# Attention and a binary network on one core: the order of TensorE's work and its PSUM banks laid out by a plan with rough clocks

### What is the reference?

```python
xn = _layernorm(x)
q, k, v = split(xn @ w_qkv + b_qkv)              # 16 heads of 16
scores = einsum('bhid,bhjd->bhij', q, k) / 4
scores = where(j >= i, scores, -inf)
s = einsum('bhij,bhjd->bhid', softmax(scores), v) @ w_out + b_out
h = concatenate([xn, -xn]) @ sign(k0)            # 512 -> 1024
h = relu(s0 * h) * 2
h = relu(s1 * (h @ sign(k1))) * 2                # 1024 -> 1024
h = s2 * (h @ sign(k2))                          # 1024 -> 256
out = x + s * silu(h)
```

### What was edited?

The sorted list and the queue of banks are replaced by a class that builds list and banks in one go. It holds a rough clock for each engine and, for each of the seven banks, the time at which its reader will have let go of it. At each point it chooses what TensorE does next from its kind of work so far ("R": scores and maxima, "F": network, "V": values), the banks that are or will soon be free, how far the network is behind its share, and how many steps of probabilities wait. It goes on with R while a pair's second bank is free within 0.25 us, with F for at least 12 matmuls where the network has enough to do, and takes R up again with five banks free out of F and four out of V. A bank is the one that its reader leaves first. The arithmetic, the tile shapes, the buffers and the waits that each use needs are the same; the number of probability slots (4) and of banks (7) is as before. Loads, masks, stores and the output's steps keep their places by step number.

```diff
+FINISH = 9
...
-def banks_of(order):
...
-            if use not in out:
-                bank = free.pop(0)
-                counts[kind] += 1
-                out[use] = (bank, *last.get(bank, (None, 0)))
-                last[bank] = (kind, counts[kind])
-            if what != "F" or arg[8]:
-                free.append(out[use][0])
-    return out
...
+class Plan:
...
+    STREAM = 2400.0
+    ENTER = {"R": 0.207, "F": 0.207, "V": 0.12}
+    SEEN, FREED = 0.28, 0.18
+    EXP, MAX, MASKED_MAX = (1430.0, 0.119), (960.0, 0.065), (960.0, 0.2)
+
+
+
+    ENOUGH = {"F": 5, "V": 4}
+    STRETCH, SLACK = 12, 40
+    STAY, SOON = 0.25, 0.6
+    WAITING = 3
+
+    AHEAD = 2
...
+    def reads(self, engine, ready, rate, columns):
+        start = max(self.clock[engine], ready + self.SEEN)
+        self.clock[engine] = start + rate[1] + columns / rate[0]
+        return self.clock[engine] + self.FREED
+
+    def take(self, key, kind):
+
+        bank = min(range(BANKS), key=lambda n: self.release[n])
+        self.clock["PE"] = max(self.clock["PE"], self.release[bank])
+        self.release[bank] = float("inf")
+        self.counts[kind] += 1
+        self.banks[key] = (bank, *self.last.get(bank, (None, 0)))
+        self.last[bank] = (kind, self.counts[kind])
+        return bank
+
+    def enter(self, mode):
+        if self.mode != mode:
+            self.clock["PE"] += self.ENTER[mode]
+            self.mode = mode
...
+    def whole_array(self):
+
+        while self.turns and self.turns[0][2] <= self.clock["PE"]:
+            n, c, _ = self.turns.pop(0)
+            self.end_span()
+            at = self.emit("negmax", n, c)
+            bank = self.take((at, 0), "ring")
+            self.clock["PE"] += 0.08
+            self.release[bank] = self.reads("DVE", self.clock["PE"], self.MAX, 400)
+            self.rows_at[n, c] = self.release[bank] + 4.5
+        while self.due:
+            self.end_span()
+            event = self.due.pop(0)
+            at = self.emit(*event)
+            bank = self.take((at, 0), "ring")
+            self.clock["PE"] += 1.73 if event[0] == "project" else 0.6
+            self.release[bank] = self.reads("DVE", self.clock["PE"], self.MAX, 600)
+            self.clock["DVE"] += 0.7
...
+    def network_behind(self):
+
+        total = sum(use[3] for use in self.uses)
+        lead = 28 * 11
+        if self.scores == 0:
+            return lead * min(1.0, self.maxima / (4 * LEAD)) - self.matmuls
+        return lead + (total - lead) * min(1.0, self.scores / 2 / (TOTAL - FINISH)) - self.matmuls
+
+    def network_from(self):
+
+        if self.use == len(self.uses):
+            return float("inf")
+        if self.done > 0:
+            return 0.0
+        kind, k, q, _ = self.uses[self.use]
+        start = min(self.release)
+        if kind != "L0" and q == 0:
+            start = max(start, self.split_at[self.needed[kind, k] - 1])
+        return start
+
+    def scores_from(self):
+        t = self.scores // 2
+        if t == TOTAL or t >= self.products + P_SLOTS:
+            return float("inf")
+        g, s = divmod(t, STEPS)
+        return self.rows_at.get((g, self.steps[s][0]), float("inf"))
+
+    def maxima_from(self):
+        if self.maxima == GROUPS * len(self.units):
+            return float("inf")
+        t = self.scores // 2 + self.AHEAD if self.scores else float("inf")
+        return 0.0 if max_step(self.maxima // 2) <= t else float("inf")
+
+    def products_from(self):
+        t = self.products
+        return self.probs_at[t] if t < self.scores // 2 else float("inf")
...
+    def take_scores(self):
+        t, pair = divmod(self.scores, 2)
+        g, s = divmod(t, STEPS)
+        c, kb, cols, _, _ = self.steps[s]
+        at = self.emit("S", g, s, pair)
+        taken = [self.take((at, half), "exp") for half in range(HALVES)]
+        self.clock["PE"] += cols / self.STREAM
+        for bank in taken:
+            self.release[bank] = self.reads("ACT", self.clock["PE"], self.EXP, cols)
+        self.scores += 1
...
+    def choose(self):
+        now = self.clock["PE"]
+        rows = min(self.scores_from(), self.maxima_from()) <= now
+        pair = sorted(self.release)[1]
+        behind = self.network_behind()
+
+        late = behind > 0 and self.scores // 2 > TOTAL - STEPS
+        network = self.network_from() <= now and behind > -self.SLACK
+        products = self.products_from() <= now
+        waiting = self.scores // 2 - self.products
+        if self.mode == "R":
+            self.begun = self.matmuls
+            if rows and pair <= now + self.STAY:
+                return "R"
+            if products and (waiting >= self.WAITING and not late or not network):
+                return "V"
+            return "F" if network else "V" if products else None
+        free = sum(at <= now + self.SOON for at in self.release)
+        if self.mode == "F":
+            if network and (self.matmuls - self.begun < self.STRETCH or late):
+                return "F"
+            if rows and free >= self.ENOUGH["F"]:
+                return "R"
+            if products and waiting >= self.WAITING:
+                return "V"
+            if network:
+                return "F"
+        elif rows and free >= self.ENOUGH["V"]:
+            return "R"
+        if products:
+            return "V"
+        if network:
+            self.begun = self.matmuls
+            return "F"
+        return "R" if rows and pair <= now + 0.4 else None
+
+    def wait(self):
+
+        now = self.clock["PE"]
+        pair = sorted(self.release)[1]
+        coming = [max(at, pair) for at in (self.scores_from(), self.maxima_from())]
+        coming += [self.products_from(), self.network_from()] + [at for _, _, at in self.turns]
+        if self.network_behind() <= -self.SLACK:
+            coming[3] = float("inf")
+        coming = [at for at in coming if now < at < float("inf")]
+        if coming:
+            self.clock["PE"] = min(coming) + 0.001
+        else:
+            self.SLACK += 8
+        self.end_span()
+        self.whole_array()
+
+    def made(self):
+        self.beside(-LEAD)
+        while self.scores < 2 * TOTAL or self.products < TOTAL or self.use < len(self.uses):
+            self.beside(self.step())
+            kind = self.choose()
+            if kind is None:
+                self.wait()
+                continue
+            if kind != "F":
+                self.end_span()
+            self.enter(kind)
+            if kind == "R":
+                scores = self.scores_from() <= self.clock["PE"]
+                if scores and self.maxima_from() <= self.clock["PE"]:
+                    ahead = max_step(self.maxima // 2) - self.scores // 2
+                    scores = ahead >= self.AHEAD or ahead > -2 and self.clock["ACT"] <= self.clock["DVE"]
+                if scores:
+                    self.take_scores()
+                else:
+                    self.take_maxima()
+            elif kind == "V":
+                self.take_products()
+            else:
+                self.whole_array()
+                self.take_network(2)
+        self.end_span()
+        self.beside(float("inf"))
+        self.whole_array()
+        return self.out, self.banks
...
-    order = in_order()
-    banks = banks_of(order)
+    order, banks = Plan().made()
```

More of the change, by code:

```diff
@@ L524 @@
 STEPS = len(main_steps())
+TOTAL = GROUPS * STEPS
 def max_step(j):
@@ L534, in max_step, with pieces_in_order, network_uses, side_events @@
     return j - M_LEAD
-def attention_events():
-    steps, units = main_steps(), max_units()
-    out = []
-    for n in range(GROUPS):
[L542 to L559, removed]
+def pieces_in_order():
+    per = PPC * CPB
+    last = [PPC * c + k for c in reversed(range(NCHUNK - CPB, NCHUNK)) for k in range(PPC)]
+    return list(range(PIECES - per)) + last
+def network_uses():
+    out = []
+    for k in range(PIECES):
+        if k == 0:
+            out += [("L0", 0, q, 8) for q in range(USES)]
+        out += [("L1", k, q, 32) for q in range(USES)]
+        if k + 1 < PIECES:
+            out += [("L0", k + 1, q, 8) for q in range(USES)]
+        out.append(("L2", k, 0, 32))
+    return out
+COMBINE = (("fetch", 0), ("fetch_heads", 0), ("bias", 2), ("invert", 3), ("spread", 5), ("scale", 7), ("project", 10))
+COMBINE_LATE = (("fetch", 0), ("fetch_heads", 0), ("bias", 1), ("invert", 2), ("spread", 3), ("scale", 4),
+                ("project", 6))
+COMBINE_LAST = COMBINE_LATE[:-1] + (("project", 5),)
+def side_events():
+    out = [(-LEAD - 1, 3.7, "split_x", 0), (-LEAD - 1, 3.8, "load_bias"), (-LEAD - 1, 3.9, "stored"),
+           (4, 1.5, "spread_bias"), (8, 1.0, "fold_bias")]
+    for n in range(GROUPS):
         for at, c, what in ((-32, 3, "load_q"), (-31, 3, "load_k"), (-26, 2, "load_q"), (-25, 2, "load_k"),
@@ L568, in attention_events @@
                 at = min(at, -LEAD - 1)
-            out.append((base + at, 3.5, what, n, c))
-    return out
```

(155 more changed lines are left out.)

### What did one profiled run look like?

The page is one execution under the profiler, slowest core; times in us unless marked ns, Lnnn a source line. Parts: engine busy times, 40 slices in busy tenths (PEclk is TensorE's granted clock), DMA queues, the critical chain, the costliest instruction groups (busy, mean ns, idle before and its releaser), DMA issues.

```text
span 2553.4 us, 50994 instructions
## 1 busy us (share of the span) xinstructions
PE 2455.9 (96%) x17616; PEld 1478.7 (58%) x17616; DVE 1823.4 (71%) x4516; ACT 1542.0 (60%) x3135; POOL 913.5 (36%) x1080
## 2 busy tenths in 40 slices
PE   7989999999999999999999999999999999999986
PEld 6877555555555555555555555555555555555552
DVE  7767867677777777777777777777767777777712
ACT  5652656666666666666666665666666665666642
POOL 1014223332433434243433433343434434343532
PEclk9998999999999999999999999999999999999986
DMA  8981111011111212131212212121212122121321
GB/s 317 356 328 45 39 29 53 21 53 29 52 35 40 74 47 69 41 86 34 77 43 69 58 35 79 44 78 41 78 36 81 42 55 67 43 73 42 95 88 47
DMA packets 157805, 192.67 MB, mean 75 GB/s; under 512 B 65276, under 2 KB 102076, under 8 KB 157560
## 3 DMA queue, kind: packets, MB, share of 16 engines
q1 hardware_dynamic: 156600, 189.41, 24.4%
q10 hardware_dynamic: 960, 0.00, 0.0%
HBM read 112.13 MB, written 76.14 MB: 74 GB/s over the span
## 4 chain that ended last, share of the span: by engine, by line
PE 86%; DMA 4%; DVE 3%; ACT 2%; POOL 2%; issue 2%; SPq 1%; POOLq 0%; ACTq 0%; DVEq 0%
PE b_ps L1083 21%; PE b_pv_ps L1061 21%; PE b_ps L1029 18%; PE b_ps L1041 11%; PE b_ps L1080 5%; PE b_ps L1087 5%; PE b_ps L1106 3%; DMA a_xs<-L_attn_x 2%; ACT b_probs L1141 1%; PE a_qk_ps L290 1%; DMA b_xs<-L_attn_x 1%; DVE a_stats L396 1%; DVE a_qk_parts L434 1%; DVE b_part_max L1196 1%; PE b_ps L1049 1%
## 5 line engine op out<-in xcount | busy, mean ns | idle before, releaser
L1141 ACT ACTIVATE b_probs<-b_ps 128x512 f32<-128x512 f32 (+3 forms) x2560 | 1216.9, 534 | 687.2 <-PE b_ps L1029 684.8
L1196 DVE TENSOR_REDUCE b_part_max<-b_ps 128x1 f32<-128x512 f32 x1536 | 976.9, 682 | 296.3 <-PE b_ps L1041 295.0
L1193 DVE CUSTOM_DVE_ANT_0 b_ps<-b_ps,k_mask 128x512 f32<-128x512 f32 (+3 forms) x1024 | 483.2, 515 | 255.0 <-PE b_ps L1041 251.6
L1061 PE MATMUL b_pv_ps<-b_probs,k_vst 128*32 128x512 f32 (+3 forms) x5120 | 604.6, 544 | 12.7 <-issue 8.6
L1029 PE MATMUL b_ps<-k_qst,k_kst 50*128 50x512 f32 (+3 forms) x2560 | 594.2, 461 | 6.2 <-DMA k_qst<-b_max_parts 3.2
L1029 PEld LDWEIGHTS b_ps<-k_qst,k_kst 50*128 50x128 f32 x2560 | 239.9, 184 | 548.7 <-DVE b_part_max L1196 193.0
L1083 PE MATMUL b_ps<-b_u_hi,k_w 128*128 128x256 f32 x2048 | 534.3, 296 | 3.9 <-POOL b_u_lo L965 3.8
L1041 PE MATMUL b_ps<-k_kst,k_qst 48*128 48x512 f32 (+3 forms) x2560 | 493.4, 379 | 28.3 <-ACT b_probs L1141 20.7
L1083 PE MATMUL b_ps<-b_u_lo,k_w 128*128 128x256 f32 x2048 | 519.9, 289 | 0.0
L1083 PEld LDWEIGHTS b_ps<-b_u_hi,k_w 128*128 128x128 f32 x2048 | 392.6, 192 | 62.9 <-issue 47.4
L963 POOL CAST b_u_hi<-b_u 128x512 fp32r<-128x512 f32 x256 | 156.1, 610 | 753.4 <-ACT b_u L1169 753.2
(11 more groups left out here) (101 smaller groups left out, 1849.9 us busy)
## 6 DMA issues: line engine op xcount, KB each, us to landing
qk_parts<-a_qk_parts SPq DMA_DIRECT2D x64, 512.0 KB, 3.8
k_kst<-qk_parts SPq DMA_DIRECT2D x384, 64.0 KB, 2.3
k_qst<-qk_parts SPq DMA_DIRECT2D x384, 64.0 KB, 2.3
a_xs<-L_attn_x SPq DMA_DIRECT2D x16, 512.0 KB, 5.6
xn_T<-a_xT SPq DMA_DIRECT2D x16, 512.0 KB, 5.1
v_plain<-a_v_out SPq DMA_DIRECT2D x16, 512.0 KB, 5.0
k_xf<-xn_T SPq DMA_DIRECT2D x32, 256.0 KB, 3.3
b_v_in<-v_plain SPq DMA_DIRECT2D x64, 128.0 KB, 2.6
```

Source lines behind the costliest of these rows:

```text
L1061: mm = pe.matmul(pv_ps[h * VW:(h + 1) * VW, 0:cols], vst[:, kb // TT, kb % TT, h, :], probs[:, s % P_SLOTS, h, 0:cols], start=start, stop= ...
L1141: act.activation(probs[:, s % P_SLOTS, h, 0:cols], ps[:, banks[place, half][0], 0:cols], ACT.Exp, scale=HD ** -0.5).then_inc(exp_done, 1)
L1193: dve.tensor_tensor_reduce(src, src, mask[:, 0:CHUNK - k0 % CHUNK], 1.0, -3.0e38, ALU.add, ALU.max, dst).then_inc(ring_read, 1)
L1196: dve.tensor_reduce(dst, src, AX_X, ALU.max).then_inc(ring_read, 1)
```

### How fast was the old version?

| | before |
|---|---|
| time, median of 3 (lowest to highest) | 2555.39 us (2551.57 to 2561.85) |
| time of the profiled execution | 2555.14 us |
| its span | 2553.4 us |
| TensorE busy | 2455.9 us, 96% |
| VectorE busy | 1823.4 us, 71% |
| ScalarE busy | 1542.0 us, 60% |
| GpSimd busy | 913.5 us, 36% |
| TensorE, 1200 to 2400 us | 1186.14 us busy, granted clock 1.00 |
| TensorE, 2400 to 2553 us | 117.34 us busy |
| TensorE waits, 400 to 2400 us, for ScalarE's exponentials | 20.9 us |

### What was expected?

It took TensorE, busy 1186 of 1200 us, to bound the attention part. From 2555 us, 122 us saved by fewer changes of kind and 7 us of new waits gave 2440 us, range 2370 to 2510 us.

### Did it help?

The kernel now needs 3.0% less time.

The changed kernel took 2480.34 us (median of four, 2475.66 to 2481.46) against 2555.42 us: 75 us less, a ratio of 0.970 (0.9676 to 0.9724). The forecast was 2440 us.

A forecast was written before the change was run, and what follows sets the result against it.

The forecast's parts named there:

- What bounds the kernel: Attention part: TensorE bounds it, busy 1186 of 1200 us, against work for 895 us on VectorE and 753 us on ScalarE.
- Price of a change: TensorE's order: each change of kind of work costs about 0.09 us on the side left and 0.10 us entered, 0.19 us.
- Number of changes: TensorE's order: about three changes of kind per step instead of four over 640 steps, 122 us saved.
- New waits of 7 us: Against the saving: VectorE busy for about 78%, bursts of six banks draining at its pace; 7 us added.
- The tail is the same: End of the kernel: claimed unchanged, so it adds nothing to the sum.
- The strongest way to the other side: TensorE waits for banks at nearly every run, 0.25 us per step, 160 us; about 2595 us; chance of slower 0.08.

### Why was the prediction right in its direction and mechanism, and wrong in parts of its sum?

The kernel went from 2555.4 to 2480.3 us, 75 us less. The main cause is that TensorE works in fewer and longer runs of scores and maxima, 975 instead of 1258, and so changes its kind of work less often, 2009 times instead of 2520. In a kernel whose plan also knows ScalarE's copy of the values' bank, ending each run after two pairs raised the time from 2442.7 to 2531.7 us for 279 more runs, 0.32 us for each. The second cause is the choice of banks: the new order with banks handed out in turn, as before, took 2514.4 us, 34 us more than the changed kernel; the old order with the new choice took 2532.8 us, 22 us less than before. So order and banks share the 75 us as 41 and 34, or as 52 and 22, by which is changed first.

The prediction said 2440 us, with 2370 to 2510 us as its range. "Extra time" below is the distance between two starts on TensorE less the time of the columns, and "waits in runs" are what goes beyond the usual 0.12 us between two pairs of one run. Step by step:

- **What bounds the kernel: right.** It took TensorE's time for changes of kind as the limit, not VectorE's or ScalarE's work. After the change VectorE is busy for 73% of the span, and from 300 to 1200 us TensorE does 6778 matmuls instead of 6513 with the same busy time.
- **Price of a change, 0.19 us for all alike: somewhat too high.** It was read from the distances between starts in the old order. Between first scores and last values 479 changes went and took about 80 us of extra time with them, waits aside: 0.17 us each. Limiting the runs to two pairs made 619 more changes and cost 89 us, 0.14 us each. One price for all hides what is paid where: 0.12 us between the first two pairs of a run (0.338 us against 0.213 us of columns; the third follows after 0.235 us), about 0.12 us on leaving it, 0.09 us on entering it from the network or 0.14 us from the values, and 0.11 us between the first and the second network matmul of a stretch. With the limit of two pairs the extra time rose by 87 us between first scores and last values: 28 us on entering runs, 20 us on leaving them, 8 us inside them and 31 us between first and second network matmuls. The Trainium skill (TensorEngine Tiling (Array Packing), "Key Properties") says that a change of tiling mode drains TensorE. The traces agree that such a change costs time: pairs on two halves of the rows, network matmuls on all 128 rows and values on 32 columns pay at their borders, while scores and maxima in one run, both in halves, hardly pay for following each other from the third pair on.
- **Number of changes: mis-sized.** It expected three a step, 640 fewer in all and 122 us saved. The order has 2009 instead of 2520, 3.14 in each of the 640 steps and 511 fewer, which at the same 0.19 us is 97 us, and at the 0.17 us found 87 us.
- **New waits of 7 us: mis-sized, and in another place.** It looked for them in the seven banks that scores, maxima and network share. Waits in runs fell, from 46 to 10 us. The new waits were at the one bank of the values: the plan lets two steps of values follow each other across the end of a chunk of queries and doesn't count ScalarE's copy of that bank, which stands behind four exponentials. This held TensorE mostly for 1.7 to 1.9 us, once in a group of heads and less regularly elsewhere, and put 42 us between values and values. Six of the seven spells at half clock (1.2 GHz) between the first scores and 2330 us begin right behind such a wait. Telling the plan of the copy took the kernel to 2442.7 us, 38 us below the changed one, with 29 us less between values and, up to 2330 us, no such spell. The spells are worth another 11 us by estimate (in their 30.7 us the changed kernel has 13.9 us of extra time, of which about 3 us are usual at full clock).
- **Choice of banks: left out of the sum.** The diff shows it, and the profile before had its sign: waits of scores and maxima for exponentials, nearly all of them of maxima, came to 20.9 us from 400 to 2400 us. It was worth 22 to 34 us, of which some 14 (old order) to 27 us (new order) were waits in runs.
- **The tail is the same: wrong by some 6 us.** From the last score to the end it is 40.1 us instead of 33.8 us. From the start of the last values to the end it is 27.7 us instead of 14.5 us, but 9 us of these 13 are the projections of the last chunk but one, which now follow the last values.
- **The start was not looked at.** The first scores come at 210.0 instead of 234.3 us. 124 of the network matmuls that stood ahead of them now come later, about 15 us of the 24 (124 x 0.118 us); the rest, some 10 us, is a gain.
- **The strongest way to the other side, plan clocks too fast and a wait of 0.25 us a step (160 us): didn't come.** The plan's own clock does run fast (2134 us for the attention part, which takes TensorE 2295 us in the trace, from 179 to 2474 us), but what it must get right is which bank is free first, and there it was good enough.

The account of the traces closes. Between first scores and last values 2304.6 us became 2236.3 us, 68.3 us less. Fewer changes gave 80 us, and waits in runs another 36 us. Two steps of values in a row took back 42 us, and the network work moved out of the start 15 us, while the projections moved behind the last values left 9 us. That is 80 + 36 - 42 - 15 + 9 = 68 us. The 80 us agree with the price of a run: with and without the limit of two pairs 83.1 us lie between, 87 us with 4 us of network work that moved, for 276 runs, 0.32 us each; the change avoids 267 runs there, which would be 84 us. With 24 us less at the start and 13 us more at the end the span falls by 79.5 us; the medians differ by 75 us.

So 2440 us was missed by 40 us through errors on both sides: banks and start, which were not in the sum, helped, while fewer changes avoided than hoped, a lower price for each, the wait for the copy and the tail took more. That the range held owes something to these errors taking opposite sides. That the plan with the copy counted takes 2442.7 us is no proof of the sum either.

Open: why the extra between the first two pairs of a run, or the first two network matmuls of a stretch, falls there and not at the border itself; why some waits at the values' bank are followed by half clock and most are not; and the tail, of which no variant was run.

### What carries over to other kernels?

Where TensorE alternates between small tiles packed side by side and full ones, count the runs of each kind in its order and price a run by the distances between starts at its borders, not by busy time; here each further run of half-row pairs cost 0.32 us, the network stretches between the runs included, and longer runs were worth more than any other part of the change. Give a PSUM bank by which reader will be done first, not in turn, when readers are of different speed (22 to 34 us here, free of cost). A list laid out by a model of clocks is only as good as the resources in it: look in the trace for the wait that the model doesn't know, often a single buffer that isn't in the pool, and put that one in. Such a wait can cost more than its own length, since the clock may fall behind it (to 0.50 in seven spells, 30.7 us in all, here).

### What did the runs show of the hardware that had not been expected?

The extra between pairs falls in the main once in a run, not between scores and maxima: 0.338 us from the first pair to the second and 0.235 us from the second to the third (512 columns, medians), the same for maxima first as for scores first and for two of a kind. Values straight behind values of the same chunk cost only 0.03 us beyond their columns (0.88 us for 512), where scores or maxima behind them cost 0.14 us. Between the first and the second network matmul of a stretch lie 0.11 us more than between the later ones (median), which is close to the 0.10 us that the second pair of a run pays beyond the third. The granted clock fell to 0.50 within 2 us after some waits of about 2 us (six times between 210 and 2330 us in the changed kernel), and did not fall in that part of the kernel whose plan knows the copy.
